# Causal attention with queries and keys split into two parts: three single-pass score products in place of one f32 product

## The diff under test

Keys and queries are stored in two parts after the side transpose: ScalarE writes the part rounded to fp32r, VectorE the rest. The scores are three products of these parts, alternating between the two heads (array halves). The normalised input and the query weights are split likewise, and the query projection becomes six fp32r matmuls (three products, two blocks of 128 features) in place of two f32 ones; projections of keys and values stay f32. The copy of the transposed probabilities of each second unit (128x512) moves from VectorE to ScalarE, ahead of the exponentials of its step. To make room, `mul` and `qr` lose their second buffer, and `prob` and `oT` one slot each; the norm of the next batch is spread over four steps.

```diff
     HEADS_CHUNK = CHUNK // B_HD
-    PSLOTS, OSLOTS = 8, 4
+    PSLOTS, OSLOTS = 7, 3
     AT_TURN, AT_VALUES, AT_O_OUT, AT_PROJECT, AT_ADD = 5, 8, 9, 11, 12
-    AT_NORM = (-28, -25, -22)
+    AT_NORM = (-29, -26, -23, -20)
     AT_Q, AT_QT = (-12, -10), (-5, -3)
     AT_HT, AT_K, AT_KT, AT_V = -17, (-16, -14), (-9, -7), (-8, -6)
     FIRST, END = AT_HT, UNITS + AT_ADD
...
         hT = t.sb("b_hT", [P, KD, SEQ])
-        mul = t.sb("b_mul", [P, 2, 2, CHUNK])
+        hT_parts = t.sb("b_hT_parts", [P, 2, KD, SEQ], F32R)
+        wq = t.sb("b_wq_parts", [P, CHUNKS, 2, KD, CHUNK], F32R)
+        mul = t.sb("b_mul", [P, 2, CHUNK])
...
-        qr = t.sb("b_qr", [P, 2, TPB, CHUNK])
-        kT = t.sb("b_kT", [P, 2, CHUNKS, SEQ])
-        qT = t.sb("b_qT", [P, 2, CPAIRS, SEQ])
+        qr = t.sb("b_qr", [P, TPB, CHUNK])
+        kT = t.sb("b_kT", [P, 2, 2, CHUNKS, SEQ], F32R)
+        qT = t.sb("b_qT", [P, 2, 2, CPAIRS, SEQ], F32R)
...
-                    w = {"k": m.wk, "v": m.wv, "q": m.wq}[what]
-                    pe.wait_ge(s_side, side("h", b, 0))
+                    pe.wait_ge(s_side_rest, side("h", b, 0))
+                    if what == "q" and b == 0:
+                        pe.wait_ge(s_wq_rest, c + 1)
                     if at:
                         last = projections[at - 1]
                         if last[0] == "v":
                             pe.wait_ge(s_v, last[1] * TPB + last[2] + 1)
                         else:
                             pe.wait_ge(s_rope_mul, 3 * roped(*last))
+                    of_tile = slice(i * P, (i + 1) * P)
                     for k in range(KD):
-                        mm = pe.matmul(ps[:, PROJ, :], hT[:, k, i * P:(i + 1) * P], w[:, k, c * CHUNK:(c + 1) * CHUNK],
-                                       start=(k == 0), stop=(k == KD - 1))
+                        if what == "q":
+                            mm = split_matmul(pe, ps[:, PROJ, :], [hT_parts[:, r, k, of_tile] for r in range(2)],
+                                              [wq[:, c, r, k, :] for r in range(2)], k == 0, k == KD - 1)
+                        else:
+                            mm = pe.matmul(ps[:, PROJ, :], hT[:, k, of_tile], {"k": m.wk, "v": m.wv}[what][:, k, :],
+                                           start=(k == 0), stop=(k == KD - 1))
                     mm.then_inc(s_proj, 1)
...
                     at = sides.index((what, n, g))
                     if at:
-                        pe.wait_ge(s_side, at)
+                        pe.wait_ge(s_side_rest, at)
...
                         for i in range(TPB):
                             at = slice((2 * g + a) * P, (2 * g + a + 1) * P)
-                            src = {"h": hr, "k": kr}[what][:, i, at] if what != "q" else qr[:, n % 2, i, at]
+                            src = {"h": hr, "k": kr, "q": qr}[what][:, i, at]
...
                     if j:
                         pe.wait_ge(s_exp, 2 * TPB * j)
-                    pe.wait_ge(s_side, max(side("k", b), side("q", n)))
+                    pe.wait_ge(s_side_rest, max(side("k", b), side("q", n)))
                     for i in range(TPB):
-                        for a in range(2):
-                            lo = a * B_HD
-                            pe.matmul(score(j, i)[:, a, :], qT[lo:lo + B_HD, n % 2, r, i * P:(i + 1) * P],
-                                      kT[lo:lo + B_HD, b % 2, c, 0:(i + 1) * P], start=True, stop=False, tile_position=(lo, 0))
+                        for q_part, k_part in ((0, 0), (0, 1), (1, 0)):
+                            for a in range(2):
+                                lo = a * B_HD
+                                pe.matmul(score(j, i)[:, a, :], qT[lo:lo + B_HD, n % 2, q_part, r, i * P:(i + 1) * P],
+                                          kT[lo:lo + B_HD, b % 2, k_part, c, 0:(i + 1) * P], start=(q_part + k_part == 0), stop=False,
+                                          tile_position=(lo, 0))
                         for a in range(2):
                             mm = pe.matmul(score(j, i)[:, a, i * P:], m.ident_bf[:, :], m.causal_bf[:, :], start=False, stop=True)
                     mm.then_inc(s_score, 1)
@@ -902,7 +912,7 @@
                     j, b, c, r, i, keys = place(u)
                     pe.wait_ge(s_prob, u + 1)
                     if u >= 2:
-                        pe.wait_ge(s_probT, u - 1)
+                        pe.wait_ge(s_probT_late if i else s_probT, j)
...
-                    pe.wait_ge(s_probT, TPB * j + TPB)
+                    pe.wait_ge(s_probT, j + 1)
+                    pe.wait_ge(s_probT_late, j + 1)
...
-                    if r >= 2:
-                        dve.wait_ge(s_r, r - 1)
+                    if r:
+                        dve.wait_ge(s_r, r)
                     src = ps[:, PROJ, :].rearrange("p (h d) -> p h d", d=B_HD)
                     cos, sin = (const(m, s)[:, i * B_HD:(i + 1) * B_HD].unsqueeze(1).to_broadcast([P, HEADS_CHUNK, B_HD])
                                 for s in ("cos", "sin"))
-                    by_cos, by_sin = (mul[:, r % 2, a, :].rearrange("p (h d) -> p h d", d=B_HD) for a in range(2))
+                    by_cos, by_sin = (mul[:, a, :].rearrange("p (h d) -> p h d", d=B_HD) for a in range(2))
...
+                def side_part(what, n, g, r):
+
+                    return {"k": kT, "q": qT}[what][:, n % 2, r, 2 * g:2 * g + 2, :].rearrange("p c n -> p (c n)")
+
+                def side_rest(what, n, g):
+
+                    dve.wait_ge(s_side, sides.index((what, n, g)) + 1)
+                    if what == "h":
+                        rest = dve.tensor_tensor(hT_parts[:, 1], hT[:, :, :], hT_parts[:, 0].bitcast(F32), ALU.subtract)
+                    else:
+                        rest = dve.scalar_tensor_tensor(out=side_part(what, n, g, 1), in0=ps[:, SIDE, :], scalar=SCALE if what == "q" else 1.0,
+                                                        in1=side_part(what, n, g, 0).bitcast(F32), op0=ALU.mult, op1=ALU.subtract)
+                    rest.then_inc(s_side_rest, 1)
...
-                    u = s - AT_TURN
-                    if 0 <= u < UNITS:
-                        j, b, c, r, i, keys = place(u)
-                        dve.wait_ge(s_probT_ps, u + 1)
-                        if j >= 3 and i == 0:
+                    j = pair_at(s, AT_TURN)
+                    if j is not None:
+                        dve.wait_ge(s_probT_ps, TPB * j + 1)
+                        if j >= 3:
                             dve.wait_ge(s_pv, j - 2)
-                        dve.tensor_copy(probT[:, j % 3, :, 0:i + 1, i * P:(i + 1) * P],
-                                        ps[:, TRANS[u % 2], 0:2 * keys].rearrange("p (a k n) -> p a k n", a=2, n=P)).then_inc(s_probT, 1)
+                        dve.tensor_copy(probT[:, j % 3, :, 0, 0:P],
+                                        ps[:, TRANS[0], 0:2 * P].rearrange("p (a n) -> p a n", a=2)).then_inc(s_probT, 1)
                     p = projection_at(s - 1)
                     if p and p[0] != "v":
                         rotate(*p)
-                    for at, part in zip(AT_NORM, (h0_variance, h0_and_square, h0_normalised)):
+                    p = side_at(s - 1)
+                    if p:
+                        side_rest(*p)
...
                     if what == "h":
                         for k in range(KD):
-                            last = act.activation(hT[:, k, :], ps[:, SIDE, k * SEQ:(k + 1) * SEQ], ACT.Copy, scale=m.ln_w[:, k:k + 1])
+                            act.activation(hT[:, k, :], ps[:, SIDE, k * SEQ:(k + 1) * SEQ], ACT.Copy, scale=m.ln_w[:, k:k + 1])
+                            last = act.activation(hT_parts[:, 0, k, :], ps[:, SIDE, k * SEQ:(k + 1) * SEQ], ACT.Copy,
+                                                  scale=m.ln_w[:, k:k + 1])
...
                 act.wait_ge(m.s_b_weights, 96)
+                for c in range(CHUNKS):
+                    act.activation(wq[:, c, 0], m.wq[:, :, c * CHUNK:(c + 1) * CHUNK], ACT.Copy).then_inc(s_wq, 1)
                 for s in range(FIRST, END):
+                    j = pair_at(s, AT_TURN + 1)
+                    if j is not None:
+                        act.wait_ge(s_probT_ps, TPB * j + TPB)
+                        if j >= 3:
+                            act.wait_ge(s_pv, j - 2)
+                        act.activation(probT[:, j % 3, :, :, P:], ps[:, TRANS[1], :].rearrange("p (a k n) -> p a k n", a=2, n=P), ACT.Copy)\
+                           .then_inc(s_probT_late, 1)
...
-                        if n >= 2:
-                            pool.wait_ge(s_side_ps, side("q", n - 2))
-                        out = qr[:, n % 2, i, :]
-                    pool.tensor_tensor(out, mul[:, r % 2, 0, :], mul[:, r % 2, 1, :], ALU.add).then_inc(s_r, 1)
+                        if n:
+                            pool.wait_ge(s_side_ps, side("q", n - 1))
+                        out = qr[:, i, :]
```

(36 more changed lines are left out.)

## The program it belongs to

```python
def _L0_ffn_ref(x, ln_w, ff_ln_w, wq, wk, wv, wo, wg, w1, w3, w2):
    ...
    B, S, D = x.shape                      # 4, 256, 256
    h = _rms(x, ln_w)
    q = (h @ wq).reshape(B, S, NHEADS, HEAD_DIM)     # 32 heads of 64
    k = (h @ wk).reshape(B, S, KVHEADS, HEAD_DIM)    # 8 heads of 64
    v = (h @ wv).reshape(B, S, KVHEADS, HEAD_DIM)
    q, k = _rope(q, k)
    g = NHEADS // KVHEADS
    k = jnp.repeat(k, g, axis=2)
    v = jnp.repeat(v, g, axis=2)
    scores = jnp.einsum('bqhd,bkhd->bhqk', q, k) / np.float32(np.sqrt(HEAD_DIM))
    causal = jnp.tril(jnp.ones((S, S), bool))
    scores = jnp.where(causal[None, None], scores, jnp.float32(-1e+30))
    attn = jax.nn.softmax(scores, -1)
    o = jnp.einsum('bhqk,bkhd->bqhd', attn, v).reshape(B, S, NHEADS * HEAD_DIM)
    x = x + o @ wo
    ...
```

## Baseline

| | before |
|---|---|
| median of 3 runs (lowest to highest) | 1435.56 us (1432.03 to 1440.67) |
| the profiled execution's own time | 1439.12 us |
| its span | 1437.3 us |
| PE busy over the span | 1290.1 us (90%) |
| PE busy, 320 to 400 us / 400 to 480 us | 76.27 / 78.07 of 80 us |
| DVE, ACT, POOL busy, 400 to 480 us | 42.68, 32.95, 32.79 of 80 us |
| granted TensorE clock, 400 to 480 us | 1.00 |

### Its profile

How to read it: one execution, slowest core, us unless ns; L and a number is a source line. 1 busy time by engine, 2 the same in 40 slices (tenths; PEclk the granted TensorE clock), 3 DMA queues, 4 the chain that set the end, 5 groups by cost and what they waited for, 6 DMA issues and landing times. The chain is left out here.

```text
span 1437.3 us, 21822 instructions
## 1 busy us (share of the span) xinstructions
PE 1290.1 (90%) x7864; PEld 996.5 (69%) x7864; DVE 718.2 (50%) x1582; ACT 613.8 (43%) x1591; POOL 514.3 (36%) x495
## 2 busy tenths in 40 slices
PE   4679995789899999986999999988999997999997
PEld 3556662356556556655888888877988987878885
DVE  3356653454654654547333333375555554733335
ACT  2746660334334334433334444345555552343332
POOL 1320001334443443423554555403222231355544
PEclk8979997899999999997999999999999997999999
DMA  6011101000000000006111111000000001243332
GB/s 223 1 37 32 32 20 45 0 1 1 1 1 0 2 1 1 1 2 189 40 49 44 44 44 44 0 20 1 1 2 1 1 1 55 74 128 103 116 85 88
DMA packets 43322, 55.16 MB, mean 38 GB/s; under 512 B 6592, under 2 KB 36032, under 8 KB 42976
## 3 DMA queue, kind: packets, MB, share of 16 engines
q1 hardware_dynamic: 43232, 53.97, 12.6%
HBM read 48.58 MB, written 1.18 MB: 35 GB/s over the span
## 5 line engine op out<-in xcount | busy, mean ns | idle before, releaser
L1067 ACT ACTIVATE b_prob<-ps,b_nmax 128x128 f32<-128x128 f32 (+1 forms) x256 | 105.1, 421 | 218.6 <-DVE b_nmax L1015 218.6
L103 PE MATMUL ps<-c_hT,c_w_parts 128*128 128x512 f32 x768 | 182.0, 393 | 0.6 <-DVEq L1317 0.6
L103 PEld LDWEIGHTS ps<-c_hT,c_w_parts 128*128 128x128 f32 x768 | 143.7, 190 | 29.2 <-issue 0.7
L103 PE MATMUL ps<-e_hT,e_up 128*128 128x512 f32 x576 | 140.6, 397 | 0.1
L1111 POOL TENSOR_TENSOR b_prob<-b_prob,b_inv 128x256 f32<-128x256 f32 (+1 forms) x128 | 103.2, 826 | 80.3 <-DVE b_inv L1010 77.1
L1725 POOL TENSOR_TENSOR d_prob<-d_prob,d_inv 128x512 f32<-128x512 f32 x64 | 66.6, 1041 | 175.2 <-DVE d_inv L1687 174.9
L1373 POOL TENSOR_TENSOR c_act<-c_hidden,c_act 128x512 fp32r<-128x512 f32 x64 | 81.6, 1296 | 131.1 <-ACT c_act L1274 131.1
L103 PEld LDWEIGHTS ps<-e_hT,e_up 128*128 128x128 f32 x576 | 109.6, 191 | 25.0 <-DVE e_hidden L1964 0.5
L672 DVE TENSOR_REDUCE a_nmax<-ps 128x2 fp32r<-128x512 f32 x128 | 81.9, 686 | 59.8 <-PE ps L558 59.6
L1025 DVE COPY b_probT<-ps 128x256 f32<-128x256 f32 (+1 forms) x128 | 70.3, 552 | 73.3 <-PE ps L908 73.3
L1015 DVE TENSOR_REDUCE b_nmax<-ps 128x2 f32<-128x256 f32 (+1 forms) x128 | 65.3, 552 | 74.9 <-PE ps L897 74.8
(11 more groups left out here) (315 smaller groups left out, 2772.0 us busy)
## 6 DMA issues: line engine op xcount, KB each, us to landing
c_w<-in_L_ffn_w SPq DMA_DIRECT2D x48, 256.0 KB, 3.2
e_raw<-in_e_blocks SPq DMA_DIRECT2D x24, 384.0 KB, 3.3
e_spread<-e_weights SPq DMA_DIRECT2D x16, 384.0 KB, 4.3
a_kz<-a_kT SPq DMA_DIRECT2D x128, 32.0 KB, 1.8
e_spread<-e_weights SPq DMA_DIRECT2D x16, 256.0 KB, 4.4
wq<-in_L_ffn_wq SPq DMA_DIRECT2D x1, 2048.0 KB, 12.5
wo<-in_L_ffn_wo SPq DMA_DIRECT2D x1, 2048.0 KB, 17.0
wq<-in_L_xattn_Wq SPq DMA_DIRECT2D x1, 2048.0 KB, 11.9
```

The costliest lines, as they stand in the source:

```text
L103: mm = pe.matmul(out, lhsT[a], rhs[b], start=start and n == 0, stop=stop and n == len(terms) - 1)
L1067: act.activation(prob[:, u % PSLOTS, a, 0:keys], score(j, i)[:, a, :], ACT.Exp, bias=nmax[:, u, a:a + 1], accum_out=total[:, u, a:a + 1]). ...
```

## On the chip

The edit hardly moved the run time (-0.35%).

| | before | after |
|---|---|---|
| median of 20 runs (lowest to highest) | 1437.91 us (1432.03 to 1443.13) | 1432.95 us (1424.03 to 1438.78) |
| ratio, with its 95% interval | | 0.9965 (0.995 to 0.998) |
| span of the profiled execution | 1437.3 us | 1429.2 us |
| first score to last pair's scores | 263.35 to 628.79: 365.4 us | 267.12 to 619.32: 352.2 us |
| last addition of the layer before to the first score | 226.53 to 263.35: 36.8 us | 224.08 to 267.12: 43.0 us |

The kernel became 5 us faster, less than a quarter of what was forecast.

The account below looks back on a forecast made before the run. TensorE was taken to set the pace where query projections run, elsewhere the loop from scores through maximum and exponentials to the next scores. Terms: -13 - 19 + 10 = -22 us, giving 1414 us, range 1398 to 1432.

Parts of the forecast that it names:

- The scores, -19 us: Score tiles: 256-key tile from 0.63 to 0.38 us, 128-key tile 0.05 us less; saves 19 us over 64 pairs.
- The overlap by alternating halves: 256-key score tile: six records of 0.127 us, alternating array halves, overlap fully and take 0.38 us.
- The projection, -13 us: Query projection on TensorE: from 1.82 to 1.42 us, six records of 0.237 us; saves 0.40 us 32 times, 13 us.
- The copy given to ScalarE hides: The 128x512 copy, 0.681 us on VectorE, mostly hides in ScalarE's 3.5 us a pair of idling before the exponentials.
- VectorE's waits, 5 us allowed: VectorE's new subtractions wait for ScalarE between maximum and rotation; 5 us allowed as a cost.
- The start, 5 us allowed for it and the side transposes: Splitting query weights at the start, plus one more VectorE step in each side transpose, costs about 5 us in all.
- The way to the slower side: Halves don't overlap (+8 us over 64 tiles), copy delays exponentials about 0.5 us (+32 us): near 1468 us; slower: chance 0.07.

## Review

### Why the prediction was wrong

The forecast was 22 us faster, 1414 us; measured were 5 us, 1432.95. The main cause of the small gain is that the new scores cost as much as the old ones. The six single-pass records of a pair's two tiles take 0.49 + 0.55 = 1.04 us, the four-record f32 products took 0.42 + 0.63 = 1.05 us. With the scores alone put back to f32 the time between the first and the last scores rose by 2.0 us in 352, not by 19. The whole kernel then stood at 0.9998 of before in place of 0.9965, 4.7 us; the part of that which lies outside the pairs is not explained, but for a start that was 1.8 us longer at a lower granted clock (0.58 over 5 us).

- **The scores, -19 us: this step failed.** It priced the six records of a 256-key tile by another layer's records of 256 columns (0.127 us) and halved that, because the two array halves should overlap fully when they alternate; and it gave the 128-key tile a small gain. Measured: 0.55 us in place of 0.38, and the 128-key tile, 0.07 us slower, lost what the other won. A record costs 0.082 us with 128 streamed columns and 0.092 with 256, so columns hardly set it. With weights for half of the queries in four of the six records the first tile fell to 0.38 us and the second stayed; with half of the streamed keys the second fell to 0.49; with both, 0.35 and 0.44. A record thus costs about the larger of a load pace and a stream pace, and the two lie close together; this picture is up to 0.04 us off in a tile, and halving the queries halves the rows written too, so the load's own part is argued. The change cut the streaming, but went from four weight loads to six.
- **The overlap by alternating halves** was read out of one number of before: four f32 records of 256 columns in 0.63 us where half of 0.455 us each would give 0.91. The same trace had the other tile, four records of 128 columns, at 0.42 us, 0.105 each where a quarter of 0.455 is 0.114: hardly any overlap. With all records of one half ahead of the other's, the tiles took 0.49 and 0.56 us, the same. The order brings nothing; whether and how far the halves stream at once is not settled. That a 256-column record costs 0.092 us here and 0.127 in the other layer speaks for some overlap, in either order.
- **The projection, -13 us: right in kind, short in size.** 1.82 us became 1.50, not 1.42: 32 x 0.32 = 10 us. A record cost 0.25 us where 0.237 was taken.
- **The copy given to ScalarE hides: right.** It takes 0.598 us ahead of the exponentials, and a pair without a projection went from 4.42 to 4.40 us.
- **VectorE's waits, 5 us allowed: not seen where queries are projected.** Pairs with a projection fell from 6.17 to 5.82 us, which is the projection and the scores alone. The one subtraction that did hold TensorE up is that of the normalised input, once per batch (below).
- **The start, 5 us allowed for it and the side transposes: about that by luck, as the mechanism was another.** The start grew by 6.2 us, mostly because two pairs of normalising instructions of VectorE went from 0.73 to 2.75 and from 0.62 to 4.77 us beside GpSimd's subtractions on the weights. With those moved behind the normalisation both were back (0.74 and 0.62 us) and the start was 4.3 us shorter.
- **Not foreseen, and in good part cancelling: the change of batch.** Where the normalisation was spread over four steps, the traces show 11.9 us less, because VectorE no longer kept a pair's maximum waiting; no run undid the spreading alone. The longer way of the normalised input (two more copies, one subtraction) made TensorE wait 3.00 us in place of 1.54 at each of three changes of batch, and behind two of them the granted clock fell (0.50 at the last, where four records took 3.78 us in place of 1.98): 8.6 us lost. With the transposes one step earlier, and half of the rest products left out, the wait and the low clock were gone, worth about 11.6 us net of the shorter scores; with half of the queries left out of the rest products and the transposes where they were, the waits were still 3.00 us.
- **The way to the slower side**, unoverlapped tiles of 0.76 us and exponentials delayed by the copy, came in neither part.

Two pages of the Trainium skill bear on this. "TensorE: Matmul & The Clock Gate", section "LDWEIGHTS (loading the stationary operand)", says that a weight load takes time by its columns, not by its rows. The first tile agrees for the columns: half of them in four of six records took it from 0.49 to 0.38 us; no run here changed the rows. By the figure of this page of the Trainium skill, 1.2 columns per nanosecond, a load of 128 columns would be an estimated 107 ns; measured was a pace of 82 ns, and the measurement decides. The Trainium skill's "SBUF — State Buffer", section "SBUF: two separate sides", says that VectorE and GpSimd share a pair of ports which one instruction holds to its end, and that only some VectorE instructions need it. The trace agrees: the TENSOR_SCALARs lasted until the subtractions beside them ended, and the statistics that ran beside a GpSimd multiplication at 476.08 us kept their 0.74 us.

### What to carry to other kernels

Price a split product by the records it will issue, at the shape it will have: with 128 or 256 streamed columns the six single-pass records of two heads cost as much here as the four f32 ones, and three single-pass products for one f32 product can thus bring nothing while ScalarE and GpSimd get more to do. A tile of a shape that no trace row has is the term to bound both ways, and a gain read out of an assumed overlap should be tried alone. When a change lengthens the way of a value that TensorE waits for once per batch, look at that one pair: a wait of 3 us there cost the slow clock behind it as well in two of three cases, and one step of lead removed both.

### What the runs showed of the hardware

- Records that use 64 of the array's rows cost 0.082 us with 128 streamed columns and 128 weight columns, and 0.092 us with 256 streamed columns; with 64 weight columns in four of six, those four cost (0.38 - 2 x 0.082) / 4 = 0.054 us each, an estimate that leaves the other two as they were.
- The order of the two halves made no difference (0.49 and 0.55 us alternating, 0.49 and 0.56 one after the other).
- In one kernel TensorE stood still for 3.00 us at three changes of batch; in the 4.5 to 5 us behind it the granted clock was 1.00, 0.66 and 0.50. The same wait does not always bring the low clock. Behind a wait of 1.54 us in the kernel before it was 1.00 (496 to 512 us).
- A GpSimd subtraction on SBUF made three kinds of VectorE instructions beside it last until it ended: 0.62 to 4.77 us (one input), 0.42 to 2.57 us (a copy, 238.12 us in the profile after), 0.69 to 2.73 us (two inputs). The statistics, at 0.74 us beside a GpSimd multiplication, were not lengthened.
